# A transformer block on eight cores: query matmuls in units of four, another filling of the last attention steps, and transposes that alternate with groups of a later slab

## What was changed

A unit of query work is 4 matmuls instead of 8, with the counts doubled to match. The last attention steps take the output slab's matmuls in other portions, and 24 of a third tile, which goes to bank 0. In the second layernorm six tiles instead of five have their last output group ahead of the loop. The last two tiles' groups are spread over the first three rounds, and in four later rounds half of the transposes is followed by eight matmuls of base slab 1. The weight pieces for those are loaded at round 2.

```diff
     def q_group(n):
-        j, g = n // 4, n % 4
+        j, g = n // 8, n % 8
...
-        for d in range(8 * g, 8 * g + 8):
+        for d in range(4 * g, 4 * g + 4):
...
-    Q_AHEAD = 32
+    Q_AHEAD = 64
...
+    FILL_BANK = [4, 5, 0]
     bank_free = [[] for _ in range(8)]
-    bank_i = [0]
+    bank_i = [1]
...
     def wo_group(s, t):
         c0, w = WO_SLABS[s]
-        if s == 0 and t < 2:
-            b, d0 = 4 + t, FILL_D
+        if s == 0 and t < 3:
+            b, d0 = FILL_BANK[t], (FILL_D if t < 2 else 24)
...
-    fill = [(t, d) for lo, hi in ((0, 24), (24, FILL_D)) for t in range(2) for d in range(lo, hi)]
+    fill = [(t, d) for lo, hi in ((0, 24), (24, FILL_D)) for t in range(2) for d in range(lo, hi)] \
+        + [(2, d) for d in range(24)]
+    FILL_TO = {125: 8, 126: 16, 127: 26, 128: 42, 129: 84}
...
-            while q_pos[0] < min(4 * len(Q_JOBS), Q_AHEAD + (224 * (k + 1) + 124) // 125):
+            while q_pos[0] < min(8 * len(Q_JOBS), Q_AHEAD + (448 * (k + 1) + 124) // 125):
                 q_next()
-        if k >= 125:
-            for t, d in fill[12 * (k - 125):12 * (k - 124)]:
+        if k in FILL_TO:
+            for t, d in fill[fill_pos:FILL_TO[k]]:
...
     def base_group(s, t):
+        if s == 1 and t < 2:
+            proj_mms(ps[2 + t][:, 0:512], ln2T, t, BA_P[1], 0, 16, [], False, t == 0, False, first=16)
+            return base_close(1, t, 2 + t, [])
...
-    LEAD = 5
+    LEAD = 6
...
-    w_last(4)
+    for t in range(4, LEAD):
+        w_last(t)
     st_d(0)
     for g in range(4):
         tr_group(0, g)
+    w6, w6_done = w_split(6, 2)
+    w7, w7_done = w_split(7, 3)
+
+    def early(t, d0):
+
+        proj_mms(ps[2 + t][:, 0:512], ln2T, t, BA_P[1], d0, d0 + 8, bank_free[2 + t] if d0 == 16 else [],
+                 False, t == 0, False, first=16)
+
...
-        b = take_bank()
+        b = t & 1
...
         if t + 1 < NT:
-            if t + LEAD < NT:
-                part, done = w_split(t + LEAD)
-                tr_group(t + 1, 0)
-                tr_group(t + 1, 1)
-                part(0, 16)
-                tr_group(t + 1, 2)
-                tr_group(t + 1, 3)
-                part(16, 32)
-                done()
+            tr_group(t + 1, 0)
+            tr_group(t + 1, 1)
+            if t == 0:
+                w6(0, 16)
+            elif t == 1:
+                w7(0, 16)
+            elif t == 2:
+                w7(16, 32)
+                w7_done()
+                load_piece(38)
+                load_piece(39)
             else:
-                for g in range(4):
-                    tr_group(t + 1, g)
+                early((t - 3) // 2, 16 + 8 * ((t - 3) % 2))
+            tr_group(t + 1, 2)
+            tr_group(t + 1, 3)
+            if t == 0:
+                w6(16, 32)
+                w6_done()
         if t + 2 == NT - 1:
             slot_free[4] = list(xr_free[0])
             slot_free[5] = list(xr_free[1])
-            load_piece(38, [sp_tok[NT - 2]])
-            for i in (36, 37, 39):
-                load_piece(i, [sp_tok[NT - 1]])
+            load_piece(36)
+            load_piece(37, [sp_tok[NT - 1]])
```

More of the change, by code:

```diff
@@ L389, in q_group @@
                  waits=ws, inc=(s_q if d == 31 else None))
-        if g == 3 and hf == 1:
+        if g == 7 and hf == 1:
             wq_done[h] = tok(s_q)
-        return (h, hf, bk, tok(s_q)) if g == 3 else None
+        return (h, hf, bk, tok(s_q)) if g == 7 else None
     def q_rope(job):
@@ L413, in q_next @@
     def q_next():
-        if q_pos[0] >= 4 * len(Q_JOBS):
+        if q_pos[0] >= 8 * len(Q_JOBS):
             return
@@ L489, in build_program @@
         if i >= 4:
-            for _ in range(2 if i < 8 else 4):
+            for _ in range(4 if i < 8 else 8):
                 if q_pos[0] < Q_AHEAD:
@@ L673, in proj_mms @@
     def proj_mms(reg, lhsT, t, pieces, d0, d1, first_waits, is_last_tile, is_first_tile,
-                 close):
+                 close, first=0):
         for d in range(d0, d1):
@@ L685, in proj_mms @@
                     reg, lhsT[:, d, t * 128:(t + 1) * 128], rhs,
-                    start=(d == 0), stop=(end and d == 31)),
+                    start=(d == first), stop=(end and d == 31)),
                  waits=ws, inc=inc)
@@ L736, in build_program @@
     FILL_D = 30
-    fill = [(t, d) for lo, hi in ((0, 24), (24, FILL_D)) for t in range(2) for d in range(lo, hi)]
+    fill = [(t, d) for lo, hi in ((0, 24), (24, FILL_D)) for t in range(2) for d in range(lo, hi)] \
+        + [(2, d) for d in range(24)]
+    FILL_TO = {125: 8, 126: 16, 127: 26, 128: 42, 129: 84}
+    fill_pos = 0
     for k in range(NSTEP + 2):
@@ L746, in build_program @@
         if k < NSTEP:
-            while q_pos[0] < min(4 * len(Q_JOBS), Q_AHEAD + (224 * (k + 1) + 124) // 125):
+            while q_pos[0] < min(8 * len(Q_JOBS), Q_AHEAD + (448 * (k + 1) + 124) // 125):
                 q_next()
-        if k >= 125:
-            for t, d in fill[12 * (k - 125):12 * (k - 124)]:
-                proj_mms(ps[4 + t][:, 0:512], attn_T, t, WO_P[0], d, d + 1,
-                         (qb_free[t] + [ae_tok[4 * FILL_D - 1]]) if d == 0 else [], False, t == 0, False)
+        if k in FILL_TO:
+            for t, d in fill[fill_pos:FILL_TO[k]]:
+                free = qb_free[t] if t < 2 else ps_sc_free[0]
+                proj_mms(ps[FILL_BANK[t]][:, 0:512], attn_T, t, WO_P[0], d, d + 1,
+                         (free + [ae_tok[4 * FILL_D - 1]]) if d == 0 else [], False, t == 0, False)
+            fill_pos = FILL_TO[k]
         if 1 <= k <= NSTEP:
@@ L912, in base_group, with w_split @@
         return base_close(s, t, b, [])
-    def w_split(t):
-        b = take_bank()
+    def w_split(t, b):
         c0, w = WO_SLABS[8]
@@ L985, in build_program @@
             slot_free[5] = list(xr_free[1])
-            load_piece(38, [sp_tok[NT - 2]])
-            for i in (36, 37, 39):
-                load_piece(i, [sp_tok[NT - 1]])
+            load_piece(36)
+            load_piece(37, [sp_tok[NT - 1]])
+    bank_i[0] = 0
     for t in range(NT):
```

## What the kernel has to compute

```python
def _L0_attn_ref(x, Wq, Wk, Wv, Wo):       # 32 heads of 128, one shared K and V head, window 512
    Qr = Q * cos + _rotate_half(Q) * sin; Kr = K * cos + _rotate_half(K) * sin
    # in windows that overlap by half: sigmoid(scores * scale) / sum, times V;
    # two windows blended with (1 - alpha), alpha
    return out @ Wo.T
def _L0_ffn_ref(x, base_W, router_W, lora_A, lora_B):
    base = x @ base_W.T                     # 4096 x 4096
    # softmax router over 8 experts, the top 2 weigh LoRA products of rank 16
    return base + inc * SCALING
x = x + _layernorm(_L0_attn_ref(_layernorm(x), Wq, Wk, Wv, Wo))
x = x + _layernorm(_L0_ffn_ref(_layernorm(x), base_W, router_W, lora_A, lora_B))
```

## Baseline

| what | value |
|---|---|
| time, median of 3 runs | 1757.65 us (1754.45 to 1759.89) |
| profiled execution, its own time | 1757.99 us |
| span of the slowest core (4) | 1756.4 us, cores 1748.6 to 1756.4 us |
| TensorE matmuls busy | 1656.5 us, 94% |
| VectorE, ScalarE, GpSimd busy | 678.8 us, 554.6 us, 136.0 us |
| chain that ended last | TensorE 79%, VectorE 9%, issue 4%, DMA 4% |
| a 1 MB weight piece, issue to landing | 15.4 us, median of 64 |

### Profiler output for the unedited kernel

How to read it: one execution, slowest core, us unless ns; L and a number is a source line. 1 busy time by engine, 2 the same in 40 slices (tenths; PEclk the granted TensorE clock), 3 DMA queues, 4 the chain that set the end, 5 groups by cost and what they waited for, 6 DMA issues and landing times.

```text
span 1756.4 us, 29404 instructions; the slowest of 8 cores (1748.6 to 1756.4 us)
## 1 busy us (share of the span) xinstructions
PE 1656.5 (94%) x10600; PEld 937.8 (53%) x10600; DVE 678.8 (39%) x1715; ACT 554.6 (32%) x894; POOL 136.0 (8%) x162
## 2 busy tenths in 40 slices
PE   2699999999999999999999999997989999999996
PEld 2566555555555655554444444466654444444753
DVE  3584555666665665551100100105762010000065
ACT  3664445544544445441000000002431000000154
POOL 0000000000000000000000000004540000000110
PEclk9899999999999999999999999998999999999998
DMA  9984433333222222247565335558759336632789
GB/s 260 271 226 74 71 52 53 55 55 55 49 50 49 49 49 49 49 79 110 83 96 92 56 52 90 96 88 152 146 129 150 53 60 99 99 54 50 143 239 288
DMA packets 31068, 176.59 MB, mean 101 GB/s; under 512 B 4048, under 2 KB 6736, under 8 KB 13136
## 3 DMA queue, kind: packets, MB, share of 16 engines
q0 software_dynamic: 19696, 122.79, 41.8%
q1 hardware_dynamic: 10944, 51.91, 9.0%
q10 hardware_dynamic: 288, 0.01, 0.0%
HBM read 262.88 MB, written 25.17 MB: 164 GB/s over the span
## 4 chain that ended last, share of the span: by engine, by line
PE 79%; DVE 9%; issue 4%; DMA 4%; ACT 3%; DVEq 1%; ACTq 0%; SPq 0%; POOLq 0%
PE ps_all L684 49%; PE ps_all L386 18%; PE ps_all L545 4%; PE ps_all L522 3%; DMA xst<-x_ext 3%; DVE ct L575 2%; PE ps_all L324 2%; PE ps_all L856 1%; ACT ct L570 1%; DVE qm L401 1%; DVE qm L400 1%; DVE qm L398 1%; PE ps_all L295 1%; ACT ln2T L844 1%; PE ps_all L902 1%
## 5 line engine op out<-in xcount | busy, mean ns | idle before, releaser
L386 PE MATMUL ps_all<-ln1T,wslot 128*128 128x512 bf16 x2048 | 464.0, 379 | 1.8 <-DVE ln1T L314 1.8
L684 PE MATMUL ps_all<-wslot,ln2T 128*128 128x512 bf16 (+1 forms) x2304 | 456.0, 356 | 0.0
L684 PE MATMUL ps_all<-wslot,attn_T 128*128 128x512 bf16 (+1 forms) x2304 | 444.6, 355 | 0.6 <-ACT attn_T L596 0.6
L701 DVE BATCH_NORM_STATS2 st<-proj 128x6 f32<-128x512 bf16 x192 | 126.4, 687 | 668.8 <-ACT proj L693 668.8
L684 PEld LDWEIGHTS ps_all<-wslot,ln2T 128*128 128x128 bf16 x2304 | 225.4, 98 | 216.0 <-issue 2.6
L684 PEld LDWEIGHTS ps_all<-wslot,attn_T 128*128 128x128 bf16 x2304 | 225.0, 98 | 216.7 <-issue 0.8
L386 PEld LDWEIGHTS ps_all<-ln1T,wslot 128*128 128x128 bf16 x2048 | 199.8, 98 | 214.8 <-issue 2.1
L693 ACT ACTIVATE proj<-ps_all 128x512 bf16<-128x512 f32 (+1 forms) x144 | 78.5, 548 | 690.7 <-PE ps_all L684 372.6
L531 ACT ACTIVATE sig<-ps_all 128x1536 bf16<-128x1536 f32 x128 | 185.6, 1450 | 3.7 <-PE ps_all L522 3.7
L545 PE MATMUL ps_all<-v_aug,sig 128*128 128x129 bf16 (+1 forms) x1536 | 116.6, 220 | 11.5 <-DVE cbl L579 10.7
L596 ACT ACTIVATE attn_T<-ps_all 128x256 bf16<-128x256 bf16 x128 | 49.1, 383 | 245.5 <-PE ps_all L591 245.5
(11 more groups left out here) (80 smaller groups left out, 875.5 us busy)
## 6 DMA issues: line engine op xcount, KB each, us to landing
wslot<-wall POOLq DMA_DIRECT2D x64, 1024.0 KB, 15.4
wslot<-wqp POOLq DMA_DIRECT2D x32, 1024.0 KB, 8.5
xst<-x_ext SPq DMA_DIRECT2D x24, 1024.0 KB, 12.4
out<-oprj SPq DMA_DIRECT2D x22, 512.0 KB, 11.8
wslot<-x_ext POOLq DMA_DIRECT2D x8, 1024.0 KB, 12.5
x_scratch<-proj SPq DMA_DIRECT2D x8, 1024.0 KB, 6.0
x1c<-x_scratch POOLq DMA_DIRECT2D x32, 256.0 KB, 9.8
out<-ost SPq DMA_DIRECT2D x10, 512.0 KB, 8.1
```

Source lines behind the costliest of these rows:

```text
L386: P.op("tensor", lambda e, d=d: e.matmul(reg, wt[:, d * 128:(d + 1) * 128], ln1T[:, d, 512 * hf:512 * (hf + 1)], start=(d == 0), stop=(d = ...
L684: P.op("tensor", lambda e, rhs=rhs, d=d: e.matmul(reg, lhsT[:, d, t * 128:(t + 1) * 128], rhs, start=(d == 0), stop=(end and d == 31)), wa ...
L701: P.op("vector", lambda e: e.bn_stats(st[:, t, k, :], src), waits=waits, inc=s_lnd)
```

## Forecast, written ahead of the run

The prediction took TensorE to bound the kernel in all three changed places, so only its idle time could be won. Terms of 10, 0.5 and 6 us summed to about 16 us: 1741.5 us, range 1734 to 1750.

## Measured

The edit saved 1.0% of the run time.

The changed kernel takes 1738.93 us (median of 4 runs, 1736.81 to 1743.75), against 1757.15 us before on the same chip: a ratio of 0.990, 95% interval 0.9874 to 0.9926, so about 18 us less. The forecast was 1741.5 us.

A forecast was written before the change was run, and what follows sets the result against it.

The forecast's parts named there:

- first term: Attention loop: about 10 us won back of the 10.7 us that TensorE idles in 48 waits for VectorE's combined tile.
- a later one: Second layernorm: early slab-1 matmuls, fewer second fillers and the moved output group together gain nearly 6 us.
- its mechanism: Attention loop: a step with 8 query matmuls is too short to cover the combine; units of four give 12 or 16.
- never under 28 in two: Attention loop: no two neighbouring steps carry less than 28 query matmuls together; part of the about 10 us expected.
- 0.5 us forecast: Last attention steps: little idle time there, so the other filling was counted as 0.5 us gained.
- one filler between the transposes: Second layernorm: one filler in the middle makes first transposes to router about 5.4 us, against 4.91 without; about 0.45 per tile.
- the loss of a second one: Second layernorm: two tiles lose their second filler, a gain of 0.3 us each.
- the output group that was moved ahead of the loop: Before the second layernorm's loop: the group, about 3.8 us, fits into the 8.0 us wait for the first normalised tile.
- 32 matmuls of slab 1: Second layernorm, four later tiles: eight early matmuls each save about 7 us of later work, at a cost of 1.8 us.
- The forecast's way to a slower kernel: Early-fetched pieces hold up GpSimd's queue and x's transfers, both 15.4 us landings reach TensorE: about 1772 us; slower 0.02.
- shorter idle times: TensorE's clock: shorter idle may keep it up, counted as 1 us gained and cancelled by a wait for weights.
- a wait for weights: A first early group that waits for its weights, counted as 1 us lost, cancelling the clock's gain.

## Looking back

### Why the total was right and its terms were not

The forecast of 1741.5 us was met (1738.93). That it came so near is partly luck: a first term that was 7 us too small was offset in part by a later one that was about 3 us too large.

**The main cause: query portions that cover the combine nearly everywhere, 17 us of about 18.** Before, 26 of the 125 attention steps carried 8 query matmuls, and in all but the last of them TensorE then reached its next product with V before VectorE had freed the bank. With units of 4 alone, and nothing else changed, the stretch from the first scores to those of step 125 fell from 591.9 to 575.0 us on the mean of the cores, and the kernel by 16.0 us. That step of the forecast, its mechanism, was right.

**The size of that term was not.** It was put at 10 us, from the idle time shown before the instructions that waited: 10.7 us in 48 waits. It was 17 us. The rows of TensorE overlap by about 0.17 us when nothing waits (sixteen matmuls of 3.62 us, the next row 3.45 us after their start), so a wait must first use up this overlap before any idle time is shown. In one pair of steps of the kernel before, 0.34 us of idle time stood for 0.89 us lost. The length of the steps tells the whole price: with 4.91 us for 16 matmuls and 4.06 for 12, a step of 8 should take about 3.2 us; all but the last took 3.6 to 4.4, and 13 delayed the step behind them as well. Added up by start times, the products with V began 21.5 us late behind the combine before, and 3.2 us after. These 18.3 us are more than the 17 us won, as after the change the scores of three late steps instead of one wait for a rotation, 0.8 us each. The Trainium skill, page "TensorE: Matmul & The Clock Gate", section "Step-by-step: what each phase is for", has the drain of one matmul lie under the next one's stream; the rows here overlap too, by 0.17 us, but no run shows how much of that is drain.

**That no two short steps are neighbours mattered as much as their length.** The forecast named both, 12 or 16 in every step and never under 28 in two. With the same units but two steps of 12 side by side, 7.6 us of the 17 were lost again, in waits for the same combine. Every second step or so VectorE also rotates a finished query block, 2.7 us, ahead of a combine of 2.8 us, so that it binds over two steps: 24 matmuls in two steps were too few when a rotation fell between (4.8 to 5.2 us for a second step of 4.06), while with 28 the product was never more than 0.3 us late.

**The last attention steps: 0.5 us forecast, none found.** This part was not run alone; the traces show it. The 24 matmuls of the third tile cost their own time there and save it in the output slabs: the stretch from step 125's scores to the first output matmul behind the last attention tile went from 21.5 to 27.1 us where the clock held, which is 5.6 us for 5.2 us of work (24 at 0.215). Step 126's scores wait for the last rotation and begin 5.7 us after step 125's whatever is put between, so the four matmuls taken out of step 125 only made that wait longer (from 1.46 to 1.98 us). On four of the eight cores TensorE was at 1.2 GHz for a while after that wait (granted clock 0.57 from 758 to 762 us on core 0), and the stretch took 28.6 to 28.7 us.

On core 0 after the change, the scores behind the wait and the eight matmuls behind them, and those of the next step:

```profile
758.42 1.44 PE L522 MATMUL ps_all<-qrT,krT 128*128 128x256 bf16 x6 [1.98 <-DVE qrT L404]
759.65 2.98 PE L685 MATMUL ps_all<-wslot,attn_T 128*128 128x512 bf16 x8
...
763.28 0.82 PE L522 MATMUL ps_all<-qrT,krT 128*128 128x256 bf16 x6
```

Six score matmuls take 1.44 instead of 0.82 us, the eight output matmuls 2.98 us, where eight of the same width take 1.89 at the full clock.

**The second layernorm: nearly 6 us forecast, 2.8 us found (1.2 to 4.4) with this part alone.** Three terms of that sum were mis-sized. A round is here one tile's turn: its router, its base slab, and the next tile's transposes. A filler is the portion of another slab's matmuls put among or behind the transposes.

First, one filler between the transposes was to cost 0.45 us per round and the loss of a second one to gain 0.3 us. The traces show 0.73 and 0 us: a round takes 13.98 us without filler and 14.7 with one or with two. On core 0 after the change, with one filler:

```profile
1236.58 1.06 PE L846 MATMUL ps_all<-identB,proj 128*128 128x128 bf16 x16
1237.47 1.91 PE L685 MATMUL ps_all<-wslot,attn_T 128*128 128x256 bf16 x16
1239.22 1.06 PE L846 MATMUL ps_all<-identB,proj 128*128 128x128 bf16 x16
1242.22 2.98 PE L862 MATMUL ps_all<-ar_s,ln2T 128*128 128x136 bf16 x32 [1.94 <-ACT ln2T L850]
```

From the first transposes to the router it is 5.64 us, the figure of the kernel before with two fillers: the first filler delays the third and fourth group of transposes, and ScalarE's two evictions behind them (1.94 us together) hide a second one completely. So the output group that was moved ahead of the loop left rounds in which it had cost nothing. It did fill its wait (8.0 to 5.2 us on the slowest cores), but that wait ends when VectorE has normalised the tile, and the first router came no earlier for it. What remains is 32 matmuls of slab 1, 6.9 us, for 4 times 0.73 us, 2.9 us: 4.0 us.

Second, a new wait of TensorE for the router's gated product `midg`, 1.3 to 1.4 us on seven of the eight cores. In GpSimd's queue the load of the first early weight piece stood in front of an addition and waited 10.70 us for TensorE to release the slot; the addition began only behind it. Core 0 after the change, GpSimd and VectorE:

```profile
1256.29 0.53 POOL L651 DMA_DIRECT2D wslot<-wall  x1 [10.70 <-PE ps_all L685]
1256.83 7.93 POOL L819 TENSOR_TENSOR proj<-proj,wslot 128x4096 bf16<-128x4096 bf16 x1
...
1261.45 3.35 DVE L874 TENSOR_SCALAR small<-rsb,small 128x8 f32<-128x8 f32 x1
...
1266.47 0.29 DVE L887 TENSOR_TENSOR midg<-rsb,small 128x128 bf16<-128x128 f32 x1 [0.17 <-DVE small L885]
```

The delayed addition ran from 1256.83 to 1264.76 us, across VectorE's small router chain, and a VectorE instruction on 8 columns, 0.23 us where no addition runs, took 3.35 us and ended at 1264.80, with the addition. With the slot released a round earlier the addition came sooner, and the wait was gone from every core. The forecast's way to a slower kernel was that the early pieces hold up GpSimd's queue and two landings of 15.4 us reach TensorE; the hold came, but cost 1.3 us. The Trainium skill, page "SBUF — State Buffer", section "Who interferes with whom", says that VectorE's second pair of SBUF ports is GpSimd's, and that an instruction which needs it blocks until the other has ended; the trace agrees, 3.35 us against 0.23.

Third, the clock. The forecast hoped that shorter idle times would keep it up, and set 1 us for it, cancelled by 1 us for a wait for weights. It went the other way: of 64 router passes (32 matmuls of one tile) on the eight cores 13 took over 2.4 us before, 19 with this part alone and 21 after the change, most such rounds about 1.65 us longer (16.35 against 14.7). The rounds with one filler end in an idle time of 1.95 us in front of the router, where two fillers left 0.2 us. That the clock falls after these waits is seen; what exactly decides in which round is left open.

With these sizes the sum would have been 4.0 less 1.3 for `midg` and about 1.2 for six more slow passes (1.65 us each, spread over eight cores), an estimate of 1.5 us from the rows above. In the profiled execution with this part alone the same stretches lose 1.7 us up to TensorE's last matmul, and another 2.3 us behind it, where the output is written. What sets that last time was not tested, and it varies: 17.7 us before, 15.4 with this part alone, and 17.8 in a run that has the whole change but pairs the steps of 12.

### What to carry to other kernels

Price a stall on TensorE by the length of the loop's step, not by the idle time in front of the waiting instruction, and take the undisturbed step from the same trace: here the idle rows showed 10.7 of 17 us. When filler work is dealt out to cover another engine's latency, what counts is the smallest portion, and, where that engine has an extra job every second step, the smallest sum of two neighbours; finer units with an even spread gave both here, with the same number of matmuls. Before filler is moved into a wait, look whether it costs anything where it is: behind a chain of evictions it may already be free.

### What the runs showed of the hardware

A short VectorE instruction (8 columns, 0.23 us) took 3.35 us while a GpSimd addition of 4,096 columns was running, and ended with it; where it began closer to the addition's end, it took 0.5 to 1.0 us and again ended with it. Other VectorE instructions went on beside the same addition at their usual length: the stats of 512 columns took 0.69 us. After a wait of TensorE of 1.95 to 1.98 us the next matmuls ran at 1.2 GHz in some rounds and at 2.4 GHz in others: the 32 router matmuls took 3.48 us in one such round of core 0 and 2.05 in another.
